# Gate logits of a routed feed-forward layer: transposed rows as the stationary operand instead of the gate's columns

**Profile.** How to read it: one execution, slowest core, us unless ns; L and a number is a source line. 1 busy time by engine, 2 the same in 40 slices (tenths; PEclk the granted TensorE clock), 3 DMA queues, 4 the chain that set the end, 5 groups by cost and what they waited for, 6 DMA issues and landing times. The chain is left out here.

```text
span 424.9 us, 13737 instructions
## 1 busy us (share of the span) xinstructions
PE 376.1 (89%) x4487; PEld 283.7 (67%) x4487; DVE 302.3 (71%) x1106; ACT 272.1 (64%) x710; POOL 200.4 (47%) x225
## 2 busy tenths in 40 slices
PE   3789999999999999999999967999997989999990
PEld 1446556565755565565656536898986979999990
DVE  2506887997988988879977996668767545665651
ACT  2556876787777778767877635665654546766760
POOL 1221144653753555546536524447545453544542
PEclk9989999999999999999999998999999899999997
DMA  6479962211221121122113236246453655544430
GB/s 201 156 173 360 361 185 85 103 58 44 100 76 62 62 100 76 43 82 99 58 47 103 77 86 194 74 119 197 116 142 114 221 180 144 139 115 125 138 92 0
DMA packets 30763, 52.11 MB, mean 123 GB/s; under 512 B 4194, under 2 KB 22758, under 8 KB 30336
## 3 DMA queue, kind: packets, MB, share of 16 engines
q1 hardware_dynamic: 24352, 34.50, 27.8%
q0 software_dynamic: 6368, 17.05, 11.0%
HBM read 28.46 MB, written 19.34 MB: 113 GB/s over the span
## 5 line engine op out<-in xcount | busy, mean ns | idle before, releaser
L501 POOL DMA_INDIRECT out<-kf,xin x71 | 69.6, 980 | 76.1 <-DVE kf L954 70.5
L468 POOL DMA_INDIRECT experts_lists<-pay,slot x64 | 63.6, 993 | 58.4 <-DVE slot L814 43.3
L1207 PE MATMUL ps_proj<-w2sb,qf 128*128 x568 | 77.4, 281 | 0.0
L1207 PEld LDWEIGHTS ps_proj<-w2sb,qf 128*128 128x128 f32 x568 | 70.6, 196 | 0.6
L617 ACT ACTIVATE xT<-ps_out 128x128 f32<-128x128 f32 x71 | 19.7, 277 | 63.4 <-PE ps_out L1189 63.3
L949 DVE TENSOR_TENSOR kf<-ps_proj,firsts_sb 128x128 f32<-128x128 f32 x71 | 20.7, 291 | 51.4 <-PE ps_proj L1207 47.5
L755 DVE RECIPROCAL rden<-den 128x512 f32<-128x512 f32 x16 | 53.5, 3344 | 4.7 <-ACT den L600 4.5
L566 ACT ACTIVATE qf<-ps_proj 128x512 f32<-128x512 f32 x32 | 17.4, 595 | 38.1 <-PE ps_feat L1052 38.1
L1195 PE MATMUL ps_feat<-xT,shared 128*128 128x128 f32 x288 | 39.6, 281 | 2.2 <-DVE shared L889 1.3
L625 ACT ACTIVATE qf<-ps_feat,shared 128x128 f32<-128x128 f32 x144 | 40.9, 375 | 0.0
L443 POOL TENSOR_TENSOR rstd<-ve,mhalf 128x4 f32<-128x4 f32 x16 | 16.7, 1042 | 50.0 <-DVE ve L658 45.6
(11 more groups left out here) (177 smaller groups left out, 962.3 us busy)
## 6 DMA issues: line engine op xcount, KB each, us to landing
xin<-experts_lists SPq DMA_DIRECT2D x71, 196.0 KB, 2.5
xall<-in_x SPq DMA_DIRECT2D x16, 256.0 KB, 2.8
pay<-modb SPq DMA_DIRECT2D x16, 256.0 KB, 2.6
modb<-modulation_rows SPq DMA_DIRECT2D x1, 3072.0 KB, 11.1
firsts_sb<-in_firsts SPq DMA_DIRECT2D x1, 2576.0 KB, 17.2
experts_lists<-padding SPq DMA_DIRECT2D x9, 196.0 KB
out<-kf,xin POOLq DMA_INDIRECT x71, 2.7
modb<-modulation_rows SPq DMA_DIRECT2D x1, 1024.0 KB, 4.7
```

What stands on the lines that cost most here:

```text
L468: g_.indirect_dma_start(out=lists, in_=pay[b.par][:, t, :], in_offset=None, out_offset=bass.IndirectOffsetOnAxis(ap=slot[b.par][:, t:t + 1 ...
L501: g_.indirect_dma_start(out=rows_out, in_=yb[u], in_offset=None, out_offset=bass.IndirectOffsetOnAxis(ap=token, axis=0), bounds_check=last ...
L1207: ins = mm(Y[u % 2][:, 0:D], g[u % R4][:, c * P:(c + 1) * P], w2sb[:, bass.ds(e * DFF + c * D, D)], start=(c == 0), stop=(c == FC - 1))
```

**Timings so far.**

- three runs: 426.7, 427.58, 430.99 us
- profiled execution: 426.68 us, its span 424.9 us
- granted TensorE clock, mean: 0.981 of full
- TensorE (PE) busy: 376.1 us, 89% of the span
- TensorE weight loads (PEld) busy: 283.7 us, 67%
- VectorE busy: 302.3 us, 71%
- ScalarE busy: 272.1 us, 64%
- GpSimd busy: 200.4 us, 47%

**Task.**

```python
h = _layernorm(x, axis=-1) * (1 + ca) + sa
x = x + ga * _L0_attn_ref(h, Wq, bq, Wk, bk, Wv, bv, Wo, bo, orf)   # q, k features exp(.), kv, den, out
h = _layernorm(x, axis=-1) * (1 + cb) + sb
# the expert layer on h:
logits = jnp.einsum('btd,de->bte', h, gate_W) + gate_b              # d = 128, e = 8
top1 = jnp.argmax(logits, axis=-1).reshape(-1)
for e in range(num_experts):
    mask = (top1 == e).astype(x.dtype)[:, None]
    out = out + (gelu(flat_x * mask @ W1[e] + b1[e]) @ W2[e] + b2[e]) * mask
```

**Patch.** The gate product swaps its operands. Before, 32 columns of the gate's weights were stationary and 128 tokens moved, four times, each result in its own group of 32 partitions: experts on partitions, tokens along the free axis. Now 128 tokens of `h2T` are stationary and the 8 columns of the gate move: tokens on partitions, 8 logits along the free axis, as VectorE wants them. ScalarE's copy `lgT` and TensorE's transpose back go, with their two semaphores. VectorE waits for the gate product itself and reads 32 adjacent columns of the bank. The two places of the gate product in the programs stay as they were.

```diff
@@ ScalarE
-            def gateT(b):
-                act.wait_ge(s_lg, b.v + 1)
-                a.activation(lgT[:], I[:, 0:P], ACT.Copy).then_inc(s_lgT, 1)
@@ ScalarE, batch
                 v_values(b)
-                if not first and not second:
-                    gateT(b + -2)
                 k_feature(b, 2)
@@ ScalarE, expert turns
-                1: [lambda: h2T_copy(end + -2)],
-                3: [lambda: gateT(end + -2)]})
+                1: [lambda: h2T_copy(end + -2)]})
...
-                5: [lambda: h2T_copy(end + -1)],
-                7: [lambda: gateT(end + -1)]})
+                5: [lambda: h2T_copy(end + -1)]})
@@ VectorE, experts
-                dve.wait_ge(s_lgt, b.v + 1)
-                s.mark(v.tensor_tensor(lg[:], I[:, P:2 * P].rearrange("p (t c) -> p t c", t=LT)[:, :, 0:E],
+                dve.wait_ge(s_lg, b.v + 1)
+                s.mark(v.tensor_tensor(lg[:], I[:, 0:LT * E].rearrange("p (t e) -> p t e", t=LT),
                                        tb(rsb[:, R_GB:R_GB + E]), ALU.add))
@@ TensorE, gate
                 pe.wait_ge(s_h2T, b.v + 1)
                 for t in range(LT):
-                    ins = mm(I[t * CW:(t + 1) * CW, 0:P], wsb[:, W_GATE:W_GATE + CW], h2T[:, t * P:(t + 1) * P],
+                    ins = mm(I[:, t * E:(t + 1) * E], h2T[:, t * P:(t + 1) * P], wsb[:, W_GATE:W_GATE + E],
                              start=True, stop=True)
                 ins.then_inc(s_lg, 1)
-
-            def gate_transpose(b):
-                pe.wait_ge(s_lgT, b.v + 1)
-                tr(I[:, P:2 * P], lgT[:], ident).then_inc(s_lgt, 1)
@@ TensorE, batch
-                if not first and not second:
-                    gate_transpose(b + -2)
                 q_features(b)
@@ TensorE, expert turns
                 2: [lambda: gate(end + -2)],
-                4: [lambda: gate_transpose(end + -2)],
...
-                0: [lambda: gate_transpose(end + -1)],
```

More of the change, by code:

```diff
@@ L181, in build @@
         h2T = sb("h2T", [P, L])
-        lgT = sb("lgT", [P, P])
         tri = sb("tri", [P, P], BF16)
@@ L290, in build @@
         s_lg = sem("gate_product")
-        s_lgT = sem("gateT_ready")
-        s_lgt = sem("gate_transposed")
         s_rt = sem("routing_step")
```

**Effect.** The edit cost 1.4% of the run time.

The changed kernel took 434.09 us (median of ten runs, 432.29 to 435.94), the kernel before 428.76 us beside it (425.99 to 433.96): a ratio of 1.0137, 95% interval 1.0095 to 1.018. It is slower, where 428.2 us was forecast and 425.5 to 431.5 us given as the range. The times of both kernels scatter by several microseconds from run to run, and that scatter turns out to be part of the story. Every ratio, interval and mean here leaves out runs more than 1.5% above the fastest one of the same kernel, while the medians are those of all runs.

A forecast was written before the change was run, and what follows sets the result against it. TensorE was taken to bound the batches: q features 0.0 to 0.16 us later, 0 to 2.3 us over 14 batches, at most 0.7 us in the experts' stage, almost nothing from ScalarE's copies; forecast 428.2 us, range 425.5 to 431.5.

The forecast's parts named there:

- bound by TensorE in the batches: Batch loop: TensorE sets the pace, idling only some tenths of a microsecond in a turn of 14.7 us.
- few moving columns do not make a product cheap: New gate product: if the 128x128 load sets the pace, eight records take 0.86 to 1.0 us, against 0.43 before.
- The strongest rival: Gate product: h2T loads do not overlap, 0.2 us a record; q features 0.65 us later, 436.5 us; slower by over 1%: 0.09.
- The sum per turn: Batch turn, gate product to q features: q features start 0.0 to 0.16 us later, 0 to 2.3 us over 14 batches.
- the experts' stage: Experts' stage: two gate products grow by about 0.5 us and two transposes go, at most 0.7 us more.
- The start of the output projection: Batch turn: projection starts at 184.40 to 184.54 instead of 184.18, since 0.22 us of idling absorb part.
- the return: Batch turn after the projection's 1.0 us: transpose gone, k feature ready by 185.0, so q features need not wait.
- ScalarE's copies buy almost nothing: ScalarE: removing 16 copies of 0.28 us, 4.5 us in all, gains almost nothing, as it mostly waits for TensorE.

**Why the forecast missed.**

**The main cause: TensorE's stream in each turn of a batch grew, and its half clock after waits came on top.** The changed kernel took 434.09 us, 1.0137 times the kernel before (1.0095 to 1.018). With its repeats the mean is 4.5 us above (433.75 us in 17 runs against 429.21 us in 57). About 2 us are the longer turn: 14.80 us instead of 14.65, twelve times, and 0.18 us in the thirteenth. When TensorE's two waits for the block table were filled with spare products in both kernels, the distance shrank to 2.05 us (430.44 against 428.39 us, means of 12 runs each, give or take 1.4 us, mean clock 0.986 in both). The other 2.5 us, give or take 1.6 by the scatter of the runs, vanish with that fill, so they come with those waits or what follows them.

**That the kernel is bound by TensorE in the batches, and that few moving columns do not make a product cheap: right.** The new product takes 0.91 us for its eight records, 0.114 us a record, where 0.86 to 1.0 us was expected. With 32 moving columns instead of 8 it takes 0.92 us and the turn stays 14.80 us, so the load of the stationary operand sets the pace. The old product took 0.43 us although 128 columns moved: its four parts ran side by side in separate groups of 32 columns, and its eight loads passed within 0.16 us, where the eight of the new one take 0.97 us. The forecast had taken 0.43 us for two such records in the setup as a sign of half clock there; the profile has no record of the clock that early, but at a granted clock of 0.50 the same kind of record later took 0.216 us, which agrees. The Trainium skill, "TensorE: Matmul & The Clock Gate", section "LDWEIGHTS (loading the stationary operand)", puts a load at the number of stationary columns divided by 1.2, in ns: an estimate by it is 107 ns for 128 columns; the trace has 114 at full clock, and 216 at half clock. In its section "Why this matters for your kernels" the same page says that small outputs placed in separate column groups overlap; the old product in this trace agrees.

The strongest rival, loads that do not overlap the short products at 0.2 us a record, did not come true. Its sum was short too: a product of 1.6 us and a projection of 1.0 us end at 186.14 us, 0.76 us behind the old start of the q features, which gives 438.2 us over 14 batches and not 436.5.

**The sum per turn: mechanism right, its size taken too low.** The forecast let the q features start 0.0 to 0.16 us later and its own sum came to 0 to 2.3 us for these turns and up to 0.7 us for the experts' stage, of which it took only 0.6 us into its time. The start of the output projection moved by 0.27 us as forecast (0.22 to 0.36). What was mis-sized is the return: the forecast let the q features start as soon as the projection's 1.0 us was over, for a return of about 0.20 us; they start 1.07 us after the projection's start instead of 1.20, which is 0.13 us back. The q features start 0.14 us later and the turn grew by 0.15 us, near the top of the range; over the batches that is 2.0 us, where the forecast took 0.6 us for everything. The experts' stage grew by less than its 0.7 us: from the transposes of the rows in its first turn to the transpose of the ninth block it took 15.88 us against 15.66, both at full clock, and to the last instruction 167.4 against 167.3 us in the two traces with full clock from there until the last blocks (the changed kernel with one gate product moved back by two blocks, and the kernel before with the two waits filled).

**That ScalarE's copies buy almost nothing: wrong.** The forecast's own sum let the k feature come earlier without the copy, yet it called the copies nearly worthless. They looked free because ScalarE has slack over the turn. But the copy could only follow the gate product, and the product had become slower. With the swapped product, and copy and transpose kept, the turn took 15.23 us and the kernel 439.35 us (1.0223): ScalarE waited 0.63 us for the product, and the q features waited for the k feature behind the copy. Removing the pair, copy and transpose together, is worth 0.43 us a turn once the product is swapped. The change is thus a swap that costs 0.58 us a turn and a removal that pays 0.43 us back.

**The step that failed most: the clock, which the sum left out.** No term stood for it; the forecast took the clock to be the same in both kernels. In the changed kernel's first trace TensorE waits 1.6 us for the block table, until 247.9 us, its granted clock is at 0.50 from 247.2 to 254.1 us, and the last batch takes 18.28 us; where the clock stays full it takes 15.4 us. With a stretch of 3.4 us it took 17.07 us. The kernel before, whose wait there was 1.9 us, kept full clock in its trace and took 15.47 us; with a spare transpose in each turn it had the half clock there too, and took 17.06 us. Over the runs, time goes with the mean granted clock: with one offset per kernel, the fit gives 0.22 us for each 0.001 of clock. The changed kernel's runs have 0.9773 on average, those before 0.9812, which is worth 0.0039 x 218 = 0.85 us. The fit takes every stretch alike: 3.4 us at half clock lower the mean by 0.0040 and so count 0.9 us in it, but in the last batch they cost 1.6 us.

**What stays open.** Of the 4.5 us, 2.0 are the turns, about 0.2 the experts' stage at full clock and about 0.85 the clock by that fit. The rest, about 1.5 us, has no measured owner. Half clock in places where it costs more than the fit says would be enough for it: one stretch of 3.4 us in the last batch costs 1.6 us, one of 6.8 us costs 2.8 us, and one of 6.8 us behind the wait for the first experts' weights costs 3.3 us, where one of 3.4 us costs 1.6. That the changed kernel has them oftener or longer is not shown: without the fill the half clock came at the first wait for the block table in four of five traces with the new gate product and in one of three with the old. A batch stage lengthened by 0.11 us a turn through a spare transpose, with the old product, cost only 0.2% (1.0018, 0.9977 to 1.006), so lengthening alone does not bring the rest. With the gate product that stands behind the wait for the first experts' weights moved two blocks back, the changed kernel was at 1.009 (1.0053 to 1.0126), an interval that overlaps that of the changed kernel; a spare product of the new form placed behind that wait in the kernel before cost nothing measurable (0.9991, 0.995 to 1.0031). Why the mean clock is lower in the changed kernel was not settled; each kernel left one or two traces.

The range missed for three reasons together. Of the 5.9 us between the forecast of 428.2 and the measured 434.09 us, 1.2 are the base (a median of 427.58 us from three runs, where ten gave 428.76), about 1.6 the turns and the experts' stage (2.2 us instead of 0.6), and about 3 are what the sum had no term for; 2.5 us went away when the two waits were filled.

**What to carry to other kernels.**

When a product's operands are swapped to save a transpose, count the stationary side first: columns that ran side by side in narrow groups become a row of full loads, and few moving columns do not pay for them. Then look at what the removed step stood behind: a copy on an engine with slack is still on the path if it follows the product that the change makes slower. Where a kernel's runs scatter by 2%, compare them at equal clock, or fill the waits in both kernels, before a difference of 1% is put down to the code.

**What the runs showed of the hardware.**

Between 20 and 360 us the half clock of TensorE came in stretches of 3.4 us or 6.8 us, and nine of ten traces have at least one of them there. Waits of 1.6 to 2.8 us stood ahead of most of them; in some the clock fell before the wait was over (at 247.2 us in a wait that ended at 247.9 us). The same wait was followed by one in some executions and not in others: behind the wait of 2.7 to 2.8 us at about 260 us the clock fell in seven of ten traces. With a gate product of the new form inside, that stretch lasted 6.8 us in five traces of five; without one it lasted 3.4 us in two of two. A stretch of 6.8 us with no such product in it came too, in the last batch of the changed kernel's first trace (247.2 to 254.1 us). Loads of 128x128 float32 operands with 8 or 32 moving columns behind them were spaced 0.114 us at full clock and 0.216 us at half clock (a product of eight records from 264.67 to 266.40 us).
